# The end of a decoder's first layer: last recurrence before the neighbouring top-k, scatters by chunk, pads on another queue

## The edit

- Last block: its recurrence moves from the shared steps 1 to 7 to the steps 0 to 4, ahead of the top-k of the block before (step 2 to step 3; its slots from step 4 to 5). Statistics, gate and top-k of the last block move two steps ahead, slots and tables from step 13 to 11. The wait of its `y_transpose` on the other block's slots falls; that block's `rank` now waits for `x2_ready`.
- Scatters: the order is chunk within choice (`k, c = n // TC, n % TC`), each chunk has its own semaphore, and a scatter waits only for the one before of its chunk; in the attention loop (`alone`) each is still waited for.
- Pads: from the SyncE queue, one or two in each of steps 18 to 31, to ScalarE's, two in each of steps 14 to 21.
- Residual buffers `x2e`: four in place of two, loaded a chunk earlier.
- The order of the GpSimd queue in `experts` stays as it was.

```diff
-        def scatter(b, n):
-            c, k = n // TOPK, n % TOPK
+        def scatter(b, n, alone=False):
+            k, c = n // TC, n % TC
...
+            wait(pool, d_scat[c], 16 * (TOPK * b + k))
...
-                in_=xg[:, b % 2, c, :], in_offset=None).then_inc(d_scat, 16)
-            pool.wait_ge(d_scat, 16 * (done + 1))
+                in_=xg[:, b % 2, c, :], in_offset=None).then_inc(d_scat[c], 16)
+            if alone:
+                pool.wait_ge(d_scat[c], 16 * (TOPK * b + k + 1))
...
-            wait(sp, d_sh[ch % 2], 16 * (ch // 2))
+            wait(sp, d_sh[ch % NX2], 16 * (ch // NX2))
...
-        residual(0)
-        residual(1)
+        for ch in range(3):
+            residual(ch)
...
-                if s >= 4:
-                    residual(s // 2)
+                if 4 <= s < 2 * NCH - 2:
+                    residual(s // 2 + 1)
...
+            if s == 6:
+                tail["wkv_store"](LAST)
             if s == 8:
-                tail["wkv_store"](LAST)
-            if s == 11:
                 tail["tokens_store"](LAST)
...
-            if NSH - 14 <= s < NSH:
-                for e in ((0, 1) if s == NSH - 14 else (2, 3) if s == NSH - 13 else (s - NSH + 16,)):
-                    pad(e)
# tensor
             if s == 3:
                 pe.wait_ge(A["k_copied"], NBLK)
+                tail["y_transpose"](LAST, NBLK, LAST - 1)
+            if s == 4:
+                pe.wait_ge(A["x2_ready"], NBLK)
                 tail["rank"](LAST - 1, NBLK)
             if s == 6:
-                tail["y_transpose"](LAST, NBLK)
-            if s == 8:
                 tail["g_transpose"](LAST)
-            if s == 9:
+            if s == 7:
                 tail["gate"](LAST)
-            if s == 12:
+            if s == 10:
                 tail["rank"](LAST, NBLK)
# scalar
+        def pad(e):
+            if e == 0:
+                act.wait_ge(A["tab_ready"], 3)
+            first = act.value_load(fill_i[0:1, e:e + 1], min_val=0, max_val=NEXP * ROWS_X + 1 - P)
+            act.dma_start(xs[bass.ds(first, P), :], zero[:, :]).then_inc(d_pad, 16)
...
-            if s == 2:
+            if s == 0:
                 tail["wkv_exp"](LAST)
+            if s == 6:
+                tail["g_copy"](LAST)
             if s == 8:
-                tail["g_copy"](LAST)
-            if s == 10:
                 tail["g_exp"](LAST)
+            if NSH - 18 <= s < NSH - 10:
+                for e in range(2):
+                    pad(2 * (s - NSH + 18) + e)
# vector
+            if s == 0:
+                tail["wkv_args"](LAST)
             if s == 1:
-                tail["wkv_args"](LAST)
+                tail["wkv_scan"](LAST)
+                tail["wkv_mix"](LAST)
             if s == 2:
+                tail["wkv_y"](LAST)
+            if s == 3:
                 tail["g_top"](LAST - 1)
-            if s == 3:
-                tail["wkv_scan"](LAST)
             if s == 4:
+                tail["wkv_add"](LAST)
+            if s == 5:
                 tail["g_slots"](LAST - 1)
                 tail["g_share"](LAST - 1)
-                tail["wkv_mix"](LAST)
-            if s == 5:
-                tail["wkv_y"](LAST)
-            if s == 7:
-                tail["wkv_add"](LAST)
                 tail["g_stats"](LAST)
+            if s == 6:
+                tail["g_apply"](LAST)
             if s == 8:
-                tail["g_apply"](LAST)
-            if s == 10:
                 tail["g_soft"](LAST)
+            if s == 9:
+                tail["g_top"](LAST)
             if s == 11:
-                tail["g_top"](LAST)
-            if s == 13:
                 tail["g_slots"](LAST)
                 tail["g_share"](LAST)
                 tail["tables"]()
```

More of the change, by code:

```diff
@@ L42 @@
 NTAB = 3
-NSTG_E, NXE, NDE, NYS = 4, 10, 4, 4
+NSTG_E, NXE, NDE, NYS, NX2 = 4, 10, 4, 4, 4
 A_PIECES, A_CONST, A_SET = 16, 5, 12
@@ L148, in memory @@
                 ("act_e", [P, 2, IEXP]), ("act_t", [HALF, 2, 2 * P]), ("y_sb", [P, NYS, DIM]),
-                ("x2e", [P, 2, DIM]), ("xe", [P, NXE, XW]))
+                ("x2e", [P, NX2, DIM]), ("xe", [P, NXE, XW]))
     assert end <= I0, (end, I0)
@@ L284, in attention_and_wkv @@
     d_tok = sem("d_tok")
-    d_scat = sem("d_scat")
+    d_scat = [sem(f"d_scat{c}") for c in range(TC)]
     id_set = sem("id_set")
@@ L459, in scatter @@
                 pool.wait_ge(d_gate, 16 * 6)
-            done = TC * TOPK * b + n
             if n == 0:
                 pool.wait_ge(share_ready, b + 1)
+            wait(pool, d_scat[c], 16 * (TOPK * b + k))
             if k == 0:
@@ L467, in scatter @@
                              ).then_inc(id_set, 1)
-            pool.wait_ge(id_set, done + done // TOPK + 2)
+            pool.wait_ge(id_set, (TOPK + 1) * TC * b + (2 * (c + 1) if k == 0 else n + 1 + TC))
             pool.indirect_dma_start(
                 out=xs, out_offset=bass.IndirectOffsetOnAxis(ap=slot[:, TC * b + c, k:k + 1], axis=0),
-                in_=xg[:, b % 2, c, :], in_offset=None).then_inc(d_scat, 16)
-            pool.wait_ge(d_scat, 16 * (done + 1))
+                in_=xg[:, b % 2, c, :], in_offset=None).then_inc(d_scat[c], 16)
+            if alone:
+                pool.wait_ge(d_scat[c], 16 * (TOPK * b + k + 1))
         def body(i, first, last):
@@ L483, in body @@
                 if j < NGRP - 1 and b >= 0:
-                    scatter(b, n)
+                    scatter(b, n, True)
                 if not (last and j == NGRP - 1):
@@ L489, in body @@
                 if j == NGRP - 1 and b >= 0:
-                    scatter(b, n)
+                    scatter(b, n, True)
                 if b >= 0:
-                    scatter(b, n + 1)
+                    scatter(b, n + 1, True)
             if not first:
@@ L610, in k_transpose, with y_transpose @@
             ch_transpose(kt_done, xk)
-        def y_transpose(i, x_done):
+        def y_transpose(i, x_done, routed):
             pe.wait_ge(y_ready, i + 1)
             pe.wait_ge(x_split, x_done)
-            wait(pe, slots_ready, i)
+            wait(pe, slots_ready, routed)
             for c in range(TC):
@@ L695, in slot_ @@
             if j == 3 and not first:
-                y_transpose(i - 1, i + 1 if last else i + 2)
+                y_transpose(i - 1, i + 1 if last else i + 2, i - 1)
             project_out(m, i, j, 1)
@@ L1062, in g_apply @@
             dve.wait_ge(g_rs, b + 1)
-            wait(dve, d_scat, 16 * TC * TOPK * (b - 1))
+            for c in range(TC):
+                wait(dve, d_scat[c], 16 * TOPK * (b - 1))
             for c in range(TC):
@@ L1293, in attention_and_wkv @@
                 d_const=d_const, ln_var=ln_var, kvar=kvar, g_var=g_var, ln_rstd=ln_rstd, krs=krs,
-                g_rs=g_rs, d_zero=d_zero)
+                g_rs=g_rs, d_zero=d_zero, x2_ready=x2_ready)
     return {"sync": sync, "gpsimd": gpsimd, "tensor": tensor, "scalar": scalar, "vector": vector}, seen
@@ L1314, in experts @@
     d_e = [sem(f"d_e{n}") for n in range(NDE)]
-    d_x2e = [sem(f"d_x2e{n}") for n in range(2)]
-    d_sh = [sem(f"d_sh{n}") for n in range(2)]
+    d_x2e = [sem(f"d_x2e{n}") for n in range(NX2)]
+    d_sh = [sem(f"d_sh{n}") for n in range(NX2)]
     d_y = [sem(f"d_y{n}") for n in range(NTAB)]
@@ L1376, in rows @@
                 sp.wait_ge(d_pad, 16 * NEXP)
-                sp.wait_ge(A["d_scat"], 16 * NBLK * TC * TOPK)
+                for c in range(TC):
+                    sp.wait_ge(A["d_scat"][c], 16 * NBLK * TOPK)
             first = sp.value_load(tab[r:r + 1, 0:1], min_val=0, max_val=NEXP * ROWS_X + 1)
             sp.dma_start(xe[:, q % NXE, :], xs[bass.ds(first, P), :]).then_inc(d_e[q % NDE], 16)
[L1381 to L1386, removed]
         def residual(ch):
-            wait(sp, d_sh[ch % 2], 16 * (ch // 2))
+            wait(sp, d_sh[ch % NX2], 16 * (ch // NX2))
             sp.wait_ge(A["d_mid"], 16 * (ch // TC + 1))
-            sp.dma_start(x2e[:, ch % 2, :], x_mid[ch * P:ch * P + P, :]).then_inc(d_x2e[ch % 2], 16)
+            sp.dma_start(x2e[:, ch % NX2, :], x_mid[ch * P:ch * P + P, :]).then_inc(d_x2e[ch % NX2], 16)
         def store_shared(ch):
             sp.wait_ge(sh_ready, ch + 1)
-            sp.dma_start(x_sh[P + ch * P:2 * P + ch * P, :], x2e[:, ch % 2, :]).then_inc(d_sh[ch % 2], 16)
+            sp.dma_start(x_sh[P + ch * P:2 * P + ch * P, :], x2e[:, ch % NX2, :]).then_inc(d_sh[ch % NX2], 16)
         sp.wait_ge(A["scores_done"], NGRP * NBLK)
@@ L1622, in take @@
                 dve.wait_ge(low_done, s + 1)
-                dve.wait_ge(d_x2e[ch % 2], 16 * (ch // 2 + 1))
-                nc.vector.scalar_tensor_tensor(x2e[:, ch % 2, :], p_y[:, 0:DIM], 0.5, x2e[:, ch % 2, :],
+                dve.wait_ge(d_x2e[ch % NX2], 16 * (ch // NX2 + 1))
+                nc.vector.scalar_tensor_tensor(x2e[:, ch % NX2, :], p_y[:, 0:DIM], 0.5, x2e[:, ch % NX2, :],
                                                ALU.mult, ALU.add).then_inc(sh_ready, 1)
```

(4 more changed lines are left out.)

## The computation

```python
x = x + attention0(layernorm(x))
x = x + wkv(w, u, layernorm(x), ctx)        # scan over the 64 tokens of each sequence
xt = layernorm(x)                           # 2048 tokens
scores = softmax(xt @ gate_w.T)             # 16 experts in 4 groups
# the best 2 groups, in them the best 4 experts, weights normalised to cw[t, e]
for e in range(16):
    out += cw[:, e:e+1] * (swiglu(xt @ up[e].T) @ down[e].T)
out += swiglu(xt @ shared_up.T) @ shared_down.T
x = x + out
...                                         # second layer: attention, scan summary, ternary FFN
```

## Baseline

| | |
|---|---|
| time, median of 3 | 1262.14 us |
| profiled execution | 1262.27 us, its span 1260.4 us, granted clock 0.961 |
| TensorE (PE) busy | 1123.6 us, 89% |
| VectorE (DVE) busy | 869.4 us, 69% |
| GpSimd (POOL) busy | 541.5 us, 43% |
| ScalarE (ACT) busy | 483.6 us, 38% |
| the chain that ended last | PE 50%, DVE 24%, issue 8%, POOL 6%, ACT 5%, DMA 5%, SPq 1% |

### One profiled run, no edit

How to read it: one execution, slowest core, us unless ns; L and a number is a source line. 1 busy time by engine, 2 the same in 40 slices (tenths; PEclk the granted TensorE clock), 3 DMA queues, 4 the chain that set the end, 5 groups by cost and what they waited for, 6 DMA issues and landing times.

```text
span 1260.4 us, 24707 instructions
## 1 busy us (share of the span) xinstructions
PE 1123.6 (89%) x8471; PEld 944.3 (75%) x8471; DVE 869.4 (69%) x2096; ACT 483.6 (38%) x1124; POOL 541.5 (43%) x584
## 2 busy tenths in 40 slices
PE   6999999998989999897667879999998999999877
PEld 5898898887888888886547769999954666666643
DVE  4757777778687677768786536676635678887753
ACT  5542434342333424322223423333314555555520
POOL 1111222143342333344243226666653357777674
PEclk9999999999999999998668989999999999999989
DMA  5405010100101001010535759777760001100010
GB/s 170 155 1 164 1 44 1 52 15 17 63 15 52 24 31 39 15 57 14 180 107 168 238 127 189 123 122 121 116 140 26 18 9 35 43 18 18 18 34 17
DMA packets 77169, 88.07 MB, mean 70 GB/s; under 512 B 11881, under 2 KB 67145, under 8 KB 77049
## 3 DMA queue, kind: packets, MB, share of 16 engines
q1 hardware_dynamic: 58072, 62.63, 16.7%
q0 software_dynamic: 14448, 19.28, 8.9%
q10 hardware_dynamic: 4528, 4.59, 1.1%
HBM read 51.79 MB, written 34.68 MB: 69 GB/s over the span
## 4 chain that ended last, share of the span: by engine, by line
PE 50%; DVE 24%; issue 8%; POOL 6%; ACT 5%; DMA 5%; SPq 1%; DVEq 0%; POOLq 0%; ACTq 0%
PE bank L1505 6%; PE bank L517 4%; PE bank L519 4%; PE bank L518 4%; DMA xs<-xg,slot 3%; PE bank L578 3%; PE bank L2020 3%; PE bank L1449 3%; PE bank L1451 2%; PE bank L1450 2%; PE bank L2001 2%; DVE at_lo L928 2%; PE bank L2035 2%; PE bank L2052 2%; PE bank L566 2%
## 5 line engine op out<-in xcount | busy, mean ns | idle before, releaser
L744 ACT ACTIVATE qk<-bank,b_col 128x256 f32<-128x256 f32 x256 | 106.9, 470 | 223.8 <-PE bank L519 212.4
L417 POOL TENSOR_TENSOR probs<-shifted,rowinv 64x512 f32<-64x512 f32 x64 | 71.0, 1109 | 275.9 <-DVE rowinv L916 209.9
L517 PE MATMUL bank<-xt_hi,w_hi 128*128 128x256 f32 x512 | 153.6, 300 | 5.3 <-DVE w_lo L880 4.9
L518 PE MATMUL bank<-xt_lo,w_hi 128*128 128x256 f32 x512 | 147.3, 288 | 0.0
L519 PE MATMUL bank<-xt_hi,w_lo 128*128 128x256 f32 x512 | 146.9, 287 | 0.0
L517 PEld LDWEIGHTS bank<-xt_hi,w_hi 128*128 128x128 f32 x512 | 101.0, 197 | 6.4 <-issue 4.5
L760 ACT ACTIVATE at_hi<-bank,b_col 128x256 fp32r<-128x256 f32 x128 | 53.7, 471 | 131.1 <-PE bank L578 131.1
L1894 POOL TENSOR_TENSOR k_bd<-qk_bd,bd_mask 128x512 f32<-128x512 f32 x64 | 67.6, 1060 | 79.6 <-PE bank L2020 67.6
L518 PEld LDWEIGHTS bank<-xt_lo,w_hi 128*128 128x128 f32 x512 | 100.9, 197 | 0.0
L1561 ACT ACTIVATE act_e<-bank 128x176 f32<-128x176 f32 x111 | 35.2, 317 | 170.6 <-PE bank L1451 170.6
L519 PEld LDWEIGHTS bank<-xt_hi,w_lo 128*128 128x128 f32 x512 | 100.5, 196 | 0.0
(11 more groups left out here) (307 smaller groups left out, 3202.3 us busy)
## 6 DMA issues: line engine op xcount, KB each, us to landing
xe<-xs SPq DMA_DIRECT2D x79, 136.0 KB
e_stage<-w_up SPq DMA_DIRECT2D x18, 352.0 KB
terms<-w_qkv SPq DMA_DIRECT2D x12, 512.0 KB, 4.6
down<-w_down SPq DMA_DIRECT2D x16, 176.0 KB
xs<-zero SPq DMA_DIRECT2D x17, 136.0 KB, 2.2
yt<-zero ACTq DMA_DIRECT2D x1, 2176.0 KB, 8.3
y<-zero ACTq DMA_DIRECT2D x1, 2176.0 KB, 14.8
xin<-x SPq DMA_DIRECT2D x8, 256.0 KB, 4.0
```

The source lines that it names most:

```text
L417: pool.tensor_tensor(probs[r, :, SEQ * s:SEQ * s + SEQ], expd[r, :, :], rowinv[r, :].unsqueeze(2).broadcast_to([SEQ, TC * GH, SEQ]), ALU.m ...
L517: nc.tensor.matmul(out, l_hi, r_hi, start=start, stop=False, skip_group_check=True)
L518: nc.tensor.matmul(out, l_hi, r_lo, start=False, stop=False, skip_group_check=True)
L744: ins = nc.scalar.activation(qk[:, par, hh, o, :], p_proj[hh % 2][:, o * TOK:o * TOK + TOK], ACT.Identity, bias=b_col[:, o, h:h + 1])
```

## Expected

Before the routed experts, VectorE, then TensorE, then the SyncE queue were taken to set the time. Minus 12 for queues, plus 7 for pads on ScalarE, minus 4 for reordering gave minus 9: 1253 us, range 1244 to 1261.

## On the chip

New time over old: 1.0041, so close to no change.

The kernel became slower: 1268.13 us (median of 9 runs) against 1262.14 (median of 9), ratio 1.0041 with a 95% interval of 1.0023 to 1.0059. 1253 us were forecast, in a range of 1244 to 1261.

What follows compares the result with a forecast made beforehand.

Steps and rivals of the forecast that it cites:

- 12 us gained by four residual buffers and pads off SyncE's queue: Before the routed experts: of 12.8 us ascribed to the SyncE queue, nearly all removed, counted as minus 12.
- 7 lost to the pads on ScalarE: Shared steps with pads: eight such steps cost up to 11 us, some fitting into slack, counted as plus 7.
- a handover to the routed experts of 4 us: End of the shared steps: estimated 4 us after sixteen undisturbed steps, so experts would start at 725.5 instead of 738.26.
- 3.4 us a step: ScalarE in shared steps with pads: 1.2 us busy plus two pads of about 1.1 us, against 2.04.
- The scatters in pairs: GpSimd's scatters, in flight by twos: they finish sooner, but were not the last wait; no size given.
- 4 us gained: Last block reordered: recurrence one step earlier, last top-k two steps earlier, fewer shared steps as filler; counted as minus 4.
- The wait behind the scatters: Last gate: GpSimd's rstd comes behind three scatters with slots only just ready; 5 us if the case against held.
- the other side: Strongest case for slower: ScalarE pays the full 11 us, the gate's wait costs 5; about 1266 us; slower 0.10.
- the two steps left over: Last block: being two steps ahead is mostly two shared steps left over; no separate price.

## Looking back

### Why the kernel became slower where a gain was forecast

- **Main cause: the new order of the last block.** It puts the other block's top-k and scatters between the last recurrence and the last gate. With the order alone put back the kernel took 0.9959 of the time before, with it 1.0041: it costs some 0.8% or 10 us, 8.8 of them seen between the first shared and the first routed product (124.26 us against 115.49).
- **Some five of these are one wait in GpSimd's queue.** The reciprocal root (rstd) of the last gate's variance stands there behind three scatters of the other block. Before, those were issued while VectorE was still in the recurrence. Now their slots come out of VectorE at 661.3 us, right ahead of the variance at 662.47, and the rstd starts at 667.57; VectorE stands idle for 4.12 us, TensorE behind it. With the rstd moved ahead of the scatters and nothing else changed, the wait is gone, the stretch is 5.1 us shorter and the kernel takes 1.0001 of the time before. The Trainium skill says on its page "PSUM — Partial Sum Buffer", section "Engine vs sequencer instructions", that "ScalarE/VectorE/GpSimdE queues are strict FIFO"; the trace agrees: GpSimd did not take the rstd at 662.47, when its input was there, but 5.1 us later, after the three scatters.
- **The remaining 3.7 us have two candidates, and how they share them stays open.** With the rstd wait removed the stretch was still 119.18 us against 115.49 with the old order. The tables of the routed experts' tiles, with which the last block ends, came 67.93 us after the first shared product, with the old order 67.96: the earlier start brought nothing forward. But TensorE had done 178 products in place of 202 by then, two shared steps less, and these follow afterwards at their full 2.04 us each. One candidate is that these steps are no longer filler between the gate's waits: with the gate's pieces put back into their old steps they cost 2.4 us there in place of 4.1, and the stretch took 116.58 us. The other is the early recurrence, which stayed early in that kernel: its tables ended 2.4 us later than with the old order at the same 202 products (70.33 against 67.96), and VectorE has a wait of 2.27 us there, for a tanh behind the recurrence's exponentials on ScalarE, that the old order filled with the other block's top-k. By the tables the shares are 1.7 and 2.4 us, by the stretch 2.6 and 1.1; two profiles of the same instructions differ by 1.5, and the times of neighbouring kernels (1.0001, 0.9989 and 0.9959 of the time before) have intervals that overlap. No run moved the recurrence alone.
- **The queue part was forecast rightly in sum, and that was luck in part: both its terms were too large.** Forecast: 12 us gained by four residual buffers and pads off SyncE's queue, 7 lost to the pads on ScalarE, 5 net. Alone it brought the kernel from 1264.19 to 1258.4 us and the stretch from 118.81 to 113.29, 5.5 us. The 12 us assumed a handover to the routed experts of 4 us behind the last undisturbed step, for which there was no row. From the seventeenth shared step to the first routed product the queue part alone took 44.50 us (734.59 less 690.09), before it was 49.45 (738.26 less 688.81). Of the 44.50, sixteen undisturbed steps are 32.64; fifteen steps took 34.36 us (724.45 less 690.09) in place of 30.6, so the pads and what else disturbed them cost 3.8 and not 7; and 8.1 are left for the handover. So 8.7 of the 12.8 us were to be had and not 12. In the kernel after, the eight steps with pads took 2.65 us each against 2.04, 4.9 in all. ScalarE was not the bound to the degree that adding its busy time had said (3.4 us a step).
- **The handover**, counted from the last pair of shared down products to the first routed one, did not shrink to 5 us with the second routed load issued ahead of the last shared store: 6.6 in place of 7.3. The first load itself is issued only behind the last store but one, which waits for its shared product.
- **The scatters in pairs** were held to be off the path, and no run speaks against it: with them the queue part took 0.9959 of the time before, without them 0.9952. Their stretch was 2.2 us longer (115.49 against 113.29), little more than chance.
- **What failed in the prediction** is the step from "the recurrence and the gate's pieces come one and two steps earlier" to "4 us gained": the order lost 8.8. The wait behind the scatters was named and priced at 5 us, rightly, but only in the sentence on the other side and not in the sum; the two steps left over, up to 4 us, were named and not priced; and that the recurrence's exponentials would now have nothing of VectorE's beside them was not seen. The 1266 us named for that other side came near the measured 1268, but half by luck: the wait was there, while ScalarE paid 4 to 5 us and not 11. In the stretch, 5.5 us less for the queues, 2.2 more with the scatters by chunk (chance, for all that is known) and 8.8 more for the order are the 5.45 of the measured slowing.

### What to carry to other kernels

When work is moved on one engine, follow each small helper operation through the queue of the other engine that does it: a queue that kept its order can now hold the helper behind work whose input comes only just before. Filler steps between the waits of a long dependent chain can cost less there than behind it (here 2.4 us for two against 4.1, from one pair of profiles); starting the chain earlier is worth something only if its end comes earlier by more than the steps left over, so count the steps done when the chain ends, in both orders. A term that is named with a price belongs in the sum, not only in the range.

### What the runs showed of the hardware

An indirect scatter landed in a median of 2.5 us from its issue, but single ones took far longer: up to 6.0 us in the kernel before, where each was waited for. In the kernel after, the first scatter of the last block but one was in the chain of waits for 3.93 us, and its landing is what the third scatter waited for. That a second scatter in flight made it slower is not shown.

```profile
662.11 3.93 DMA xs<-xg,slot
```

TensorE's granted clock was 0.66 on average up to the tables in the kernel after, 0.73 before and in the kernel with the rstd ahead of the scatters. In the kernel after, TensorE had no product from 661.7 to 669.1 us; the clock was 0.96 from 662 to 664, then 0.50, the lower of its two levels (1.2 GHz), until 674, and 0.99 from there to 680. So the products behind the wait began at the lower level. With the rstd moved, the clock was at 0.50 from 666 to 668 and 0.99 from 668 to 672. This may be why removing 4.12 us of idle time gave back 5.1; no run tested it.
